# A graph network's second layer: 280 instead of 224 sorted edge columns, its side work spread over 50 halves, and products that nobody reads

## The diff under test

The sorted part grows to 280 columns, the gathered part falls to 504. A half carries 3, 3, 2, 3, 3 and 2 sorted tiles in turn, and 126 halves, six to a body, make the loop. The gather ring has three slots instead of four; the relation-masked rows have six slots instead of two. The 54 unrolled halves carry the transposes in 50 of them and the degrees in between. In the other 72 halves TensorE runs three products of 512 columns whose result is not read. GpSimd's arithmetic for the order (bucket codes, records, ranks) goes to VectorE and ScalarE, where the rank is a maximum taken straight from PSUM instead of a product and a sum. The first gathers and SyncE's loads are released ahead of the last preparations.

```diff
-SC = 224
-SH = SC // 2
+SC = 280
+NPART = 4
+SH = SC // NPART
-BODY = UG // 4
+BODY = UG // 6
+HALVES = (3, 3, 2, 3, 3, 2)
+EARLIER = (0, 3, 6, 8, 11, 14)
-WU, WT = 64, 128
+WU, WT = 48, 144
-HOOKED = 8
+HOOKED = 5
-        PEEL = 32
+        PEEL = 54
...
-                    pool.indirect_dma_start(out=GM[:, k, t * D:(t + 1) * D], out_offset=None, in_=msg_table,
-                                            in_offset=bass.IndirectOffsetOnAxis(ap=IDX[:, k, t:t + 1], axis=0)).then_inc(s_gath[k], 16)
+                    pool.indirect_dma_start(out=GM[:, k % 3, t * D:(t + 1) * D], out_offset=None, in_=msg_table,
+                                            in_offset=bass.IndirectOffsetOnAxis(ap=IDX[:, k % 3, t:t + 1], axis=0)).then_inc(s_gath[k % 3], 16)
...
-                L.do(nc.gpsimd.tensor_tensor(SEV[:, 0:w, :], SEV[:, 0:w, :], BR[:, j % 2, 0:w, :], ALU.mult))
-                L.do(nc.gpsimd.tensor_tensor(RANK[:, 0:w, :], RANK[:, 0:w, :], SEV[:, 0:w, :], ALU.add))
...
+                    vec.tensor_tensor(RANK, RANK, found, ALU.max).then_inc(s_max, 1)
...
+            pe.sem_inc(s_seg, 3)
             pe.wait_ge(s_most1, 1)
-            pe.sem_inc(s_seg, 4)
             pe.sem_inc(s_gg, 4)
...
+            def in_degrees(m):
+
+                pe.wait_ge(s_tx, len(CH) + ROWDONE[m] + 1)
+                pe.wait_ge(s_ty, LOWER[-1] + LOWER[ROWDONE[m]])
+                for q in range(NT):
+                    last = nc.tensor.matmul(psum[:, USEG[0], P + m:P + m + 1], lhsT=adj_blk[:, q, m, :], rhs=onesh[:, 0:1], start=(q == 0), stop=(q == NT - 1))
...
+            def tile_segments(k, e, begun):
+                if begun:
+                    pe.wait_ge(s_gacc, e + (2 - HALVES[(k - 1) % 6]))
+                for i in range(HALVES[k]):
+                    pe.wait_ge(s_gw, e + (i + 3))
+                    pe.sem_inc(s_mark, 1)
+                    nc.tensor.matmul(psum[0:D, TSEG[k % 2], WT * i:WT * i + WT], lhsT=WG[3 * (k % 2) + i], rhs=OHD[3 * (k % 2) + i], start=True, stop=True).then_inc(s_gseg, 1)
...
+            def unread():
+
+                for _ in range(3):
+                    nc.tensor.matmul(psum[:, 0, :], lhsT=identh[:, :], rhs=adj[:, 0:512], start=True, stop=True)
...
+                    for t in range(EARLIER[k], EARLIER[k] + HALVES[k]):
+                        tile_gather(t % 4, pair + t // 2, e + t, tused + (t // 4 * 16 + 16))
+                    if more:
+                        unread()
...
-            with pe.Fori(PEEL // 4, BODY) as i:
-                body1(i)
+            with pe.Fori(PEEL // 6, BODY) as i:
+                body1(i, more=True)
```

More of the change, by code:

```diff
@@ L456, in cut @@
             return slice(start, start + n) if isinstance(start, int) else bass.ds(start, n)
-        PEEL = 32
+        PEEL = 54
         BEFORE = [j * len(CH) // (PEEL - 4) for j in range(PEEL - 3)]
+        ROWDONE = [max(n for n, c in enumerate(CH) if c[0] == m) for m in range(NT)]
+        COUNTED = [[] for _ in range(PEEL)]
+        for m in range(NT):
+            j = next(j for j in range(3, PEEL, 2) if BEFORE[min(j - 1, PEEL - 4)] > ROWDONE[m] and len(COUNTED[j]) < 2)
+            COUNTED[j].append(m)
         def st(k, n=1):
@@ L601, in _ @@
             nc.gpsimd.memset(adj_f[:, ZERO0:ROW0], 0.0).then_inc(s_zero, 1)
+            L.did(nc.gpsimd.memset(TRI, 1.0))
+            L.do(nc.gpsimd.memset(STEPW, 1.0))
+            L.did(nc.gpsimd.affine_select(out=TRI, in_=TRI, compare_op=ALU.is_gt, fill=0.0, base=0, pattern=[[1, P]], channel_multiplier=-1))
+            L.did(nc.gpsimd.affine_select(out=STEPW, in_=STEPW, compare_op=ALU.is_gt, fill=0.0, base=-(NPART - 1) * SH, pattern=[[1, (2 * NPART - 1) * SH]], channel_multiplier=-1))
+            L.do(nc.gpsimd.iota(CMP, pattern=[[1, ST]], base=0, channel_multiplier=0, allow_small_or_imprecise_dtypes=True))
+            L.do(nc.gpsimd.affine_select(out=TRI, in_=TRI, compare_op=ALU.not_equal, fill=BIGRANK, base=0, pattern=[[-1, P]], channel_multiplier=1))
+            pool.sem_inc(s_tri, 1)
             pool.wait_ge(s_rowready, 7)
@@ L628, in _ @@
[L628 to L633, removed]
@@ L642, in _ @@
[L642 to L651, removed]
@@ L672, in _ @@
[L672 to L676, removed]
+            pool.wait_ge(s_slots, 1)
+            pool.wait_ge(s_frec, 4)
             for c0, c1, frec in FREC:
@@ L708, in _ @@
                 with pool.Fori(pool.snap(first, min_val=0, max_val=1), BODY) as i:
-                    g = pool.snap(p * UG + i * 4)
-                    for k in range(4):
+                    g = pool.snap(p * UG + i * 6)
+                    for k in range(6):
                         gather(k, g)
@@ L765, in totals @@
                 for e, b in enumerate(range(2 * j, min(NBK, 2 * j + 2))):
-                    for h in range(2):
+                    for h in range(NPART):
                         last = nc.tensor.matmul(psum[0:SH, 0, h * NBK + b:h * NBK + b + 1], lhsT=BR[:, j % 2, e, h * SH:(h + 1) * SH], rhs=onesh[:, 0:1], start=True, stop=True)
@@ L772, in offsets @@
                 pe.wait_ge(s_tri, 1)
-                for h in range(2):
-                    nc.tensor.matmul(psum[0:NBK, 1, 0:SC], lhsT=TOT[:, h * NBK:(h + 1) * NBK], rhs=STEPW[:, (1 - h) * SH:(3 - h) * SH], start=(h == 0), stop=(h == 1))
-                for h in range(2):
-                    last = nc.tensor.matmul(psum[0:NBK, 1, SC:SC + 1], lhsT=TOT[:, h * NBK:(h + 1) * NBK], rhs=onesh[0:SH, 0:1], start=(h == 0), stop=(h == 1))
+                for h in range(NPART):
+                    nc.tensor.matmul(psum[0:NBK, 1, 0:SC], lhsT=TOT[:, h * NBK:(h + 1) * NBK], rhs=STEPW[:, (NPART - 1 - h) * SH:(2 * NPART - 1 - h) * SH],
+                                     start=(h == 0), stop=(h == NPART - 1))
+                for h in range(NPART):
+                    last = nc.tensor.matmul(psum[0:NBK, 1, SC:SC + 1], lhsT=TOT[:, h * NBK:(h + 1) * NBK], rhs=onesh[0:SH, 0:1], start=(h == 0), stop=(h == NPART - 1))
                 last.then_inc(s_off, 1)
@@ L786, in rank @@
                 if j >= 2:
-                    pe.wait_ge(s_rankc, j - 1)
+                    pe.wait_ge(s_max, j - 1)
                 for e, b in enumerate(range(2 * j, min(NBK, 2 * j + 2))):
-                    out = psum[:, 2 + j % 2, e * SC:(e + 1) * SC]
+                    out = psum[:, 2 * (j % 2) + e, 0:SC]
                     pick = identh[0:NBK, b:b + 1].broadcast_to((NBK, P))
@@ L796, in between @@
             def between(at):
-                if 19 <= at and (at - 19) % 2 == 0 and (at - 19) // 2 < PAIRB:
-                    totals((at - 19) // 2)
-                if at == 72:
+                if 3 <= at and (at - 3) % 2 == 0 and (at - 3) // 2 < PAIRB:
+                    totals((at - 3) // 2)
+                if at == 56:
                     offsets()
-                if at == 81:
+                if at == 65:
                     starts()
-                if 96 <= at and (at - 96) % RSTEP == 0 and (at - 96) // RSTEP < PAIRB:
-                    rank((at - 96) // RSTEP)
+                if 78 <= at and (at - 78) % 2 == 0 and (at - 78) // 2 < PAIRB:
+                    rank((at - 78) // 2)
             def steps(i, h, hooked):
@@ L935, in segments @@
+            def segments(k, g, used, counted=()):
                 pe.wait_ge(s_woh, g + 1)
-                pe.wait_ge(s_gath[k], used)
+                pe.wait_ge(s_gath[k % 3], used)
                 pe.wait_ge(s_acc, g + 1)
                 pe.sem_inc(s_mark, 1)
+                for m in counted:
+                    in_degrees(m)
                 for t in range(4):
-                    last = nc.tensor.matmul(psum[0:D, USEG[k % 2], 0:WU], lhsT=GM[:, k, t * D:(t + 1) * D],
+                    last = nc.tensor.matmul(psum[0:D, USEG[k % 2], 0:WU], lhsT=GM[:, k % 3, t * D:(t + 1) * D],
@@ L955, in tile_gather, with body1 @@
                 nc.tensor.matmul(psum[:, 6 + t % 2, 0:RG * D], lhsT=OHT1[0:QB, t * P:(t + 1) * P], rhs=TB[0:QB, t, :], start=True, stop=True).then_inc(s_gg, 1)
-            def body1(b, first=False, extra=None):
+            def unread():
+                for _ in range(3):
+                    nc.tensor.matmul(psum[:, 0, :], lhsT=identh[:, :], rhs=adj[:, 0:512], start=True, stop=True)
+            def body1(b, first=False, extra=None, more=False):
                 at = (lambda v: v) if isinstance(b, int) else pe.snap
-                g, e, n, used, tused = at(b * 4), at(b * 8), at(b * 2), at(b * 64), at(b * 32)
-                for k in range(4):
+                g, e, pair, used, tused = at(b * 6), at(b * 16), at(b * 8), at(b * 128), at(b * 64)
+                for k in range(6):
@@ L961, in body1 @@
                     if extra:
-                        extra(b * 4 + k, 0)
+                        extra(b * 6 + k, 0)
                     if not (first and k < 2):
-                        for u in range(2):
-                            tile_segment(k % 2, u, e + (2 * k - 4 + u))
```

(176 more changed lines are left out.)

237 lines of the change are left out of this document (94 added, 143 removed).

## The computation

```python
h1 = jax.nn.relu(jnp.einsum('ni,rij->nrj', inputs, weight1) + bias1)
h2 = jnp.einsum('nrj,rjo->nro', h1, weight2)      # 8 relations
msg = h2[src, rel_type] * norm                    # one row of 48 per edge
agg = jax.ops.segment_sum(msg, dst, num_segments=inputs.shape[0])
return jax.nn.relu(agg + bias2)
```

## Where the time went without the edit

| what | value |
|---|---|
| time, median of 3 | 2859.29 us (2855.02 to 2860.81) |
| profiled execution | 2867.34 us, span 2865.6 us |
| busy: PE, DVE, POOL, ACT | 80%, 65%, 57%, 34% |
| PE clock granted, mean | 0.88 |
| second layer's gathers | 560, from 617.1 to 1354.3 us |
| adjacency build | about 70 to 380 us |

### Profiler output for the unedited kernel

One profiled execution on the slowest core, in us unless ns is written; L12 is line 12 of the kernel. 1 busy time (PEld: TensorE's weight loads), 2 busy tenths in 40 slices (PEclk: granted clock), 3 DMA queues, 4 the chain that ended last, 5 costly groups with the idle time before them and its releaser, 6 DMA issues.

```text
span 2865.6 us, 68312 instructions
## 1 busy us (share of the span) xinstructions
PE 2278.8 (80%) x18737; PEld 1572.1 (55%) x18738; DVE 1852.4 (65%) x6335; ACT 977.6 (34%) x2660; POOL 1637.7 (57%) x1717
## 2 busy tenths in 40 slices
PE   2888899866676666666699999798888888888887
PEld 2433479655564444444699999544444444444443
DVE  7999975356756666666766666655555555555555
ACT  2655770125533333333000000244444444444442
POOL 6245777636667777776000000277777777777773
PEclk9999998859966665565799999699999999999997
DMA  1000000122223333332000000233333333333322
GB/s 38 1 1 10 1 3 3 44 60 62 67 61 73 70 70 73 70 70 60 13 2 3 2 2 2 36 53 53 51 52 52 52 52 51 52 52 52 51 53 31
DMA packets 249340, 115.06 MB, mean 40 GB/s; under 512 B 154019, under 2 KB 248059, under 8 KB 249184
## 3 DMA queue, kind: packets, MB, share of 16 engines
q1 hardware_dynamic: 198768, 79.14, 11.6%
q0 software_dynamic: 50416, 33.72, 8.6%
HBM read 104.79 MB, written 7.92 MB: 39 GB/s over the span
## 4 chain that ended last, share of the span: by engine, by line
POOL 24%; PE 21%; issue 19%; DMA 3%; DVE 2%; ACT 1%; POOLq 0%; DVEq 0%; ACTq 0%
POOL adj L723 17%; PE psum L875 12%; POOL scr L697 7%; DMA scr<-msg_table,scr 2%; PE psum L870 2%; PE psum L940 1%; DMA adj<-node_table,adj 1%; PE psum L955 1%; PE psum L1059 1%; PE psum L1069 1%; PE psum L1075 1%; PE psum L1053 1%; PE psum L1062 1%; PE psum L948 1%; PE psum L1037 1%
## 5 line engine op out<-in xcount | busy, mean ns | idle before, releaser
L723 POOL DMA_INDIRECT adj<-node_table,adj x784 | 753.1, 961 | 722.7 <-issue 702.0
L697 POOL DMA_INDIRECT scr<-msg_table,scr x560 | 537.6, 960 | 224.7 <-issue 157.4
L875 PE MATMUL psum<-scr,adj 128*128 128x144 bf16 x6600 | 414.5, 226 | 0.0
L875 PEld LDWEIGHTS psum<-scr,adj 128*128 128x128 f16 x6600 | 412.9, 98 | 0.0
L1218 ACT ACTIVATE scr<-psum,side 128x48 f32<-128x48 f32 x1120 | 233.4, 317 | 142.5 <-PE psum L955 103.4
L1883 DVE CAST adj<-psum 128x192 bf16<-128x192 f32 x196 | 70.1, 358 | 314.1 <-PE psum L1075 312.2
L940 PE MATMUL psum<-scr 128*48 128x64 f32 x1120 | 127.4, 282 | 165.3 <-DMA scr<-msg_table,scr 88.9
L1453 DVE TENSOR_SCALAR scr<-iota_all,scr 128x250 f16<-128x250 f16 (+1 forms) x784 | 240.6, 371 | 0.2 <-DVE scr L1423 0.2
L1166 ACT ACTIVATE adj<-psum 128x250 f32 (+1 forms) x392 | 181.5, 487 | 132.7 <-PE psum L820 128.4
L813 PE MATMUL psum<-scr 128*128 128x250 f16 (+1 forms) x784 | 188.3, 326 | 45.4 <-DVE scr L1456 20.9
L1053 PE MATMUL psum<-ident,adj 128*64 128x128 f32 x784 | 118.6, 274 | 131.2 <-issue 65.8
(11 more groups left out here) (363 smaller groups left out, 3817.3 us busy)
## 6 DMA issues: line engine op xcount, KB each, us to landing
scr<-msg_table SPq DMA_DIRECT2D x280, 93.8 KB
adj<-rel_rows SPq DMA_DIRECT2D x196, 128.0 KB
adj<-node_table,adj POOLq DMA_INDIRECT x784
scr<-msg_table,scr POOLq DMA_INDIRECT x560
scr<-src_rows SPq DMA_DIRECT2D x70, 128.0 KB
adj<-in_edge_attr_dram SPq DMA_DIRECT2D x390, 16.0 KB
msg_table<-scr SPq DMA_DIRECT2D x25, 192.0 KB, 1.9
rec_table<-rel_b,idx_msg POOLq DMA_INDIRECT x140
```

The costliest lines, as they stand in the source:

```text
L697: pool.indirect_dma_start(out=GM[:, k, t * D:(t + 1) * D], out_offset=None, in_=msg_table, in_offset=bass.IndirectOffsetOnAxis(ap=IDX[:, k ...
L723: pool.indirect_dma_start(out=G3[:, k, t, 0:D], out_offset=None, in_=node_table, in_offset=bass.IndirectOffsetOnAxis(ap=IDX3[:, k, t:t + 1 ...
L875: last = nc.tensor.matmul(psum[:, 3 + (b - 1) % 5, (m - m0) * PART:(m - m0 + 1) * PART], lhsT=adj_blk[:, q, m, :], rhs=parts[:, q, :, :], ...
```

## A guess before measuring

GpSimd's gathers were taken to bound the second layer: 653 us instead of 738, 85 us less. With 5 us from the build and 5 us from earlier first gathers, it predicted 2765 us, between 2738 and 2815 us.

## Measured

Faster: a run takes 3.1% less time than it did.

The kernel takes 2767.09 us (median of 4, 2763.57 to 2772.17) where the kernel before takes 2857.15 us (median of 4, 2854.44 to 2860.81): a ratio of 0.9685, with a 95% interval of 0.9665 to 0.9706, and 90 us less. The profiled execution has a span of 2766.3 us.

The account below looks back on a forecast made before the run.

Parts of the forecast that it names:

- GpSimd sets the late halves: Second layer, 1100 to 1200 us: GpSimd issues gathers without gaps, about 5.06 us a half, and sets the pace.
- The predicted 5.1 us: Second layer after the change: each of the 72 later halves takes 5.1 us, 367 us in all.
- VectorE at 4.3 us: Second layer, late halves: VectorE's cost scaled by 4/3 for 2.67 tiles, at most 4.3 us, under GpSimd's 5.06 us.
- The layer was predicted 85 us shorter: Second layer: 126 halves instead of 140, 286 + 367 = 653 us instead of about 738 us.
- 5.3 us assumed: Second layer, first 54 halves: 5.3 us each, 286 us, with transposes and degrees spread over 50 halves instead of 32.
- The build was predicted 5 us shorter: Adjacency build: moving the ranking from GpSimd to VectorE cuts both ways and saves 5 us.
- some 30 us of freed one-hots: Adjacency build: one-hots go at 56 in 20 us with GpSimd idle, 40 while it computes; worth some 30 us.
- 25 us of new work on VectorE: Before the second layer: the ranking moved from GpSimd gives VectorE about 25 us of new work.
- The products that nobody reads: Second layer, later halves: TensorE's unread products fit in if its clock then rises; no gain counted.
- The way to slower: Second layer at TensorE's low clock: halves of 7.6 then 5.9 us, 835 us, time about 2955 us; chance of slower 0.05.
- The early start: Start of the second layer: the first gathers no longer wait for the preparation, 5 us saved.
- The scatters ended about where they did: Before the second layer: the 56 more scatters start earlier and should end about where they did.

## Afterwards

### Why the prediction was right, and which of its terms were not

The main cause of the 90 us: the second layer runs 126 halves instead of 140, because 56 edge columns moved from GpSimd's gathers to sorted tiles, and a rolled half with 2.67 tiles takes 5.12 us where one with two took 5.10. Fourteen halves of 5.1 us are 71 us; the transposes and degrees in the unrolled halves, which cost 27 us above the pace of the rolled ones before (190 us for 32 halves) and 37 us after (314 us for 54), took some 10 of them back. That left 58 us, from 741 to 683 us between the first tile product and the last addition. Another 22 us came from the adjacency build, which ended at 352.8 us instead of 374.9. The predicted 2765 us met the measured 2767 us by luck in part: the layer gained 27 us less than predicted and the build 17 us more.

**GpSimd sets the late halves: true before, not alone after.** The prediction read the gap-free gathers of the kernel before as the pace, 5.06 us a half (its row, 80 gathers in 100 us, gives 5.0). Leaving out one of four gathers there took the rolled halves from 5.10 to 4.22 us, which shows that GpSimd set them and that 0.9 us of room lay below. In the changed kernel leaving out the same gather left them at 5.10 us: the extra tiles had filled that room. There VectorE's in-order stream is as long as GpSimd's: in 250 us it waited 1.2 us for anything else, and taking some 0.5 us of one-hots from each half, with a gather left out too, brought them to 4.93 us. GpSimd's own four gathers take 5.0 us (0.94 us each and 0.30 us between), so two or three limits meet within 0.2 us. The predicted 5.1 us was right, but the prediction put VectorE at 4.3 us by scaling its busy time by 4/3. It was busy 4.0 us a half, and its waits on itself, which the scaling left out, added 1.0 us.

**The layer was predicted 85 us shorter and became 58 us shorter.** The term that was mis-sized is the unrolled halves: 5.3 us assumed, 5.8 us measured, 54 of them. The prediction took it that spreading the transposes over more halves would nearly hide them. It hides a part: with 36 unrolled halves instead of 54 they took 6.58 us each and the kernel 2783 us, 16 us more. But GpSimd does not hold the unrolled halves. With three gathers instead of four they went only from 5.8 to 5.7 us; with two of VectorE's one-hots out as well, to 5.4 us.

**The build was predicted 5 us shorter and became 22 us shorter.** The prediction set some 30 us of freed one-hots against 25 us of new work on VectorE. The durations of the one-hots and of the comparisons beside them fell from 330 to 283 us in all, 47 us. The new work (18.6 us of it the maxima taken from PSUM) took part of that back, and VectorE's busy time in the build fell from 307 to 283 us. That arithmetic on GpSimd costs the build as much was shown by putting 57 element-wise products back on GpSimd, which nothing but its own scatters waited for: the build ended 33 us later and the kernel took 2797 us. The trace shows a pair of one-hots at 1.83 us while GpSimd computed against 0.61 us without. The Trainium skill, on the page "SBUF — State Buffer", section "Who interferes with whom", says that VectorE in its two-port modes and GpSimd exclude each other for a whole instruction, the later one blocking fully; the trace agrees, with each one-hot stretched to about 0.91 us, the mean length of the GpSimd operations, though it does not name the mode that the one-hots run in.

**The products that nobody reads.** The prediction let them fit in if the clock rose, and gave them no gain. Without them the kernel took 2761.9 us, against 2767.1 us with them, at a granted clock of 0.75 instead of 0.86 between 950 and 1200 us, and the gathers came at the same rate. They are not part of the gain.

**The way to slower did not come.** It needed the low clock and a chain that grows by 4/3, to 7.6 us in the unrolled halves and 5.9 us in the others. The rolled halves did not grow, since before the change that chain had room below GpSimd's pace (4.22 us with a gather left out); their granted clock was 0.85 instead of 0.63, and without the extra products the lower clock of 0.75 cost nothing. The unrolled halves took 5.8 us, with the side work spread over more of them.

**The early start.** The first gathers now start at 580.2 us instead of 617.1, but the first tile product came only 24 us earlier, 22 of which the build had given. So the stretch between the build and the first tile product became 2 us shorter, not 5 us; what releasing the gathers early is worth by itself no run shows. The scatters ended about where they did, as predicted: 280 of them started at 185.6 us instead of 224 at 266.3, and the last started at 551 us instead of 560.

What stays open: which limit lies at 4.9 us below VectorE's; what besides VectorE's work holds the unrolled halves; what the ring of three slots, the six slots for masked rows and the narrower windows contribute, which no run changed by themselves; and 4 us less in the third layer, whose code is almost the same (455.1 to 450.9 us).

### What to carry to other kernels

When an engine is gap-free and sets a loop, leave out a share of its work and see how far the loop falls: that is the room for moving work off it, and the same cut after the move tells whether the pace has passed to another engine. Scale the second engine's whole stream, with its waits on itself, and not its busy share alone. Where VectorE is the limit, arithmetic on GpSimd beside it is not free: compare the duration of one VectorE operation in stretches with and without it.

### What was not expected of the hardware

57 GpSimd operations of 0.91 us cost 33 us of a stage in which VectorE was busy nearly all the time (313 of 320 us), more than half of their length, although the two share no data. One-hots, with one tensor input, went from 0.3 to 0.9 us. Of the eleven comparisons of two tensors that started between 72 and 116 us, nine kept their 0.41 us and two took 1.05 us or more. One of the nine started at 93.43 us, just ahead of the GpSimd operation that started at 93.50.

The clock granted to TensorE between 950 and 1200 us, as a mean between its two levels (1.00 is 2.4 GHz, 0.50 is 1.2 GHz), was 0.60 with two tiles a half, 0.75 with 2.67 tiles and no extra products, and 0.86 with them. Between the last two the pace was the same. With two tiles and one gather fewer, at 4.22 us a half, it was 0.79.
